# The attention stage of a fused layer: GpSimd adds the probability tiles, the ring grows to twelve, maxima go over 1024 columns

**Trace summary.** The page is one execution under the profiler, slowest core; times in us unless marked ns, Lnnn a source line. Parts: engine busy times, 40 slices in busy tenths (PEclk is TensorE's granted clock), DMA queues, the critical chain, the costliest instruction groups (busy, mean ns, idle before and its releaser), DMA issues. The chain is left out here.

```text
span 961.0 us, 19638 instructions
## 1 busy us (share of the span) xinstructions
PE 834.8 (87%) x5787; PEld 347.9 (36%) x5787; DVE 640.5 (67%) x1258; ACT 439.4 (46%) x906; POOL 290.3 (30%) x211
## 2 busy tenths in 40 slices
PE   2577774999999999999999999999995756999996
PEld 1344430222222222222222222222223546888885
DVE  4769836877777777777777777777713773555553
ACT  1557650355555555555555555555560113434332
POOL 1012234132423324233242342432422402323322
PEclk9779995799999999999999999999997857999998
DMA  8458522211111111111111211211004422122110
GB/s 316 159 170 272 171 89 66 56 51 51 46 37 53 50 51 36 45 52 35 57 44 31 67 36 32 67 33 51 28 28 127 139 45 56 45 66 67 52 54 13
DMA packets 53823, 70.65 MB, mean 74 GB/s; under 512 B 11020, under 2 KB 46800, under 8 KB 51600
## 3 DMA queue, kind: packets, MB, share of 16 engines
q1 hardware_dynamic: 40080, 45.10, 15.3%
q10 hardware_dynamic: 10752, 16.78, 5.5%
q0 software_dynamic: 2944, 8.14, 3.0%
HBM read 55.24 MB, written 15.61 MB: 74 GB/s over the span
## 5 line engine op out<-in xcount | busy, mean ns | idle before, releaser
L747 DVE TENSOR_REDUCE max_part<-ps_m 128x1 f32<-128x512 f32 x512 | 331.8, 683 | 107.4 <-PE ps_m L623 105.6
L730 ACT ACTIVATE p_ring<-ps_e 128x512 f32<-128x512 f32 x512 | 281.5, 595 | 264.3 <-PE ps_e L677 264.2
L623 PE MATMUL ps_m<-k_st,q_st 96*128 (+1 forms) x512 | 203.3, 398 | 31.1 <-DVE max_part L747 17.2
L607 POOL TENSOR_SCALAR stage<-stage 128x1024 f32<-128x1024 f32 x32 | 88.6, 2769 | 357.0 <-DMA stage<-in_W 357.0
L677 PE MATMUL ps_e<-q_st,k_st 98*128 98x512 f16 x512 | 196.1, 387 | 0.0
L644 PE MATMUL ps_o<-p_ring,v_head 128*32 128x512 f32 x1024 | 136.4, 605 | 0.0
L653 PE MATMUL ps_d<-p_ring,ones_b 128*32 128x512 f32 x1024 | 136.3, 604 | 0.0
L677 PEld LDWEIGHTS ps_e<-q_st,k_st 98*128 (+1 forms) x512 | 49.0, 97 | 218.0 <-issue 100.4
L1281 ACT ACTIVATE hid<-ps_h,b_b 128x128 f32<-128x128 f32 x184 | 52.5, 369 | 86.5 <-DVE b_b L1299 52.1
L623 PEld LDWEIGHTS ps_m<-k_st,q_st 96*128 96x128 f16 x512 | 50.4, 99 | 90.3 <-DVE max_part L747 55.0
L1220 PE MATMUL ps_h<-th,w1h 128*128 128x128 f16 x368 | 60.9, 229 | 5.0 <-DVE tl L1293 3.3
(11 more groups left out here) (191 smaller groups left out, 1003.4 us busy)
## 6 DMA issues: line engine op xcount, KB each, us to landing
adj_b<-in_adj SPq DMA_DIRECT2D x16, 1024.0 KB, 5.2
stage<-in_W ACTq DMA_DIRECT2D x32, 512.0 KB, 3.4
k_st<-kh_scratch SPq DMA_DIRECT2D x24, 128.0 KB, 2.4
q_st<-qh_scratch SPq DMA_DIRECT2D x96, 32.0 KB, 1.7
x_all<-in_x SPq DMA_DIRECT2D x4, 512.0 KB, 6.1
hx_scratch<-x_b SPq DMA_DIRECT2D x16, 128.0 KB, 3.8
xn_scratch<-xn_b SPq DMA_DIRECT2D x16, 128.0 KB, 1.7
qh_scratch<-qk SPq DMA_DIRECT2D x16, 128.0 KB, 1.9
```

The source lines that it names most:

```text
L607: nc.gpsimd.tensor_scalar(raw, raw, WS, None, ALU.mult).then_inc(w_step, 1)
L623: nc.tensor.matmul(ps_m[j % 2][:, :], q_st[0:QW, c, (j // NG) * P:(j // NG + 1) * P], k_st[0:QW, par, (j % NG) * GW:(j % NG + 1) * GW].rea ...
L730: nc.scalar.activation(p_ring[:, j % PR, :], ps_e[j % 2][:, :], ACT.Exp, scale=SCALE / MS).then_inc(probs_ready, 1)
L747: nc.vector.tensor_reduce(max_part[:, i:i + 1], ps_m[i % 2][:, :], AX.X, ALU.max).then_inc(piece_max[i % 2], 1)
```

**Timings so far.**

- time, median of 3 runs: 966.76 us (961.49 to 967.75)
- the profiled execution's own time: 962.77 us
- its span: 961.0 us
- busy: PE, DVE, ACT, POOL: 834.8, 640.5, 439.4, 290.3 us
- window 300 to 600 us, busy: PE, DVE, ACT, POOL: 291.4, 228.0, 160.9, 100.9 us
- maxima, L747: 512 times, 683 ns
- exponentials, L730: 512 times, 595 ns
- GpSimd scaling of a weight piece, L607: 32 times, 2769 ns

**Reference program.**

```python
q = (x @ Wq + bq).reshape(b, s, H, HD)
k = (x @ Wk + bk).reshape(b, s, H, HD)
v = (x @ Wv + bv).reshape(b, s, H, HD)
scores = jnp.einsum('bqhd,bkhd->bhqk', q, k) / jnp.sqrt(jnp.float32(HD))
attn = jax.nn.softmax(scores, axis=-1)
o = jnp.einsum('bhqk,bkhd->bqhd', attn, v).reshape(b, s, d) @ Wo + bo
```

**Patch.**

- GpSimd adds the four tiles of a ring group in pairs: one instruction of 1024 columns for each group, giving two tiles (pair_sum). TensorE's matmuls with ones read these, so a unit has 8 of them in place of 16.
- The ring has twelve tiles, three groups. It is free when the values matmuls and GpSimd's adds are done.
- The values are read from v_all in place; DVE's copy of a head's values goes.
- A maximum goes over 1024 columns in two banks; ps_s and ps_r now lie in ps_d's bank.
- ScalarE takes the copy of the sums from DVE, and the weights' first float16 part from GpSimd. The weight loads move from ScalarE's queue to SP's, and their buffer from two to one.
- The sum over the strips is 4 matmuls of 256 columns in place of 8 of 128.
- All 32 units are written out in place of a loop over heads.

```diff
-    PIECES = NT
+    PAIRS = NT // 2
     GROUPS = NT // KG
+    RING = 3
...
-        p_ring = sb("p_ring", [P, PR, GW])
-        stage = sb("stage", [P, 2, FF])
-        max_part = sb("max_part", [P, PIECES])
+        p_ring = sb("p_ring", [P, RING, KG, GW])
+        pair_sum = sb("pair_sum", [P, 2, 2, GW])
+        stage = sb("stage", [P, FF])
+        max_part = sb("max_part", [P, PAIRS])
...
-        v_head = sb("v_head", [P, 2, NT, HD])
...
-        o_raw, d_raw = sb("o_raw", [P, GW]), sb("d_raw", [P, GW])
+        od_raw = sb("od_raw", [P, GT, 2, P])
         inv, o_unit = sb("inv", [P, P]), T["o_unit"]
-        ps_m = [ctx.enter_context(nc.psum_tensor(f"ps_m{n}", [P, 512], F32)) for n in range(2)]
-        ps_e = [ctx.enter_context(nc.psum_tensor(f"ps_e{n}", [P, 512], F32)) for n in range(2)]
-        ps_o = ctx.enter_context(nc.psum_tensor("ps_o", [P, 512], F32))
-        ps_d = ctx.enter_context(nc.psum_tensor("ps_d", [P, 512], F32))
-        ps_s = ctx.enter_context(nc.psum_tensor("ps_s", [P, 512], F32))
-        ps_r = ctx.enter_context(nc.psum_tensor("ps_r", [P, 512], F32))
+        ps_m = [ps(f"ps_m{n}", [P, 2, 512]) for n in range(2)]
+        ps_e = [ps(f"ps_e{n}", [P, 512]) for n in range(2)]
+        ps_o, ps_d = ps("ps_o", [P, 512]), ps("ps_d", [P, 512])
+        ps_s, ps_r = ps_d[:, 0:2 * P], ps_d[0:GT, 2 * P:3 * P]
...
-            with pool.Fori(0, E) as e:
...
-                    nc.gpsimd.tensor_scalar(raw, raw, WS, None, ALU.mult).then_inc(w_step, 1)
-                    pool.wait_ge(w_step, 1)
-                    nc.gpsimd.tensor_copy(hi, raw).then_inc(w_step, 1)
-                    pool.wait_ge(w_step, 2)
-                    pool.sem_clear(w_step)
-                    nc.gpsimd.tensor_tensor(lo, raw, hi, ALU.subtract).then_inc(w_split, 1)
+            def scale_weights(u):
+                pool.wait_ge(w_loaded, 16 * (u + 1))
+                nc.gpsimd.tensor_scalar(stage[:, :], stage[:, :], WS, 1.0, ALU.mult, ALU.mult).then_inc(w_scaled, 1)
+            def add_pairs(u, g):
+                n = GROUPS * u + g
+                pool.wait_ge(probs_ready, KG * (n + 1))
+                if g % 2 == 0 and n:
+                    pool.wait_ge(sums_done, n // 2)
+                tiles = p_ring[:, n % RING, :, :]
+                nc.gpsimd.tensor_tensor(pair_sum[:, g % 2, :, :], tiles[:, 0:2, :], tiles[:, 2:4, :], ALU.add).then_inc(pairs_added, 1)
+            scale_weights(0)
+            for u in range(UNITS):
+                add_pairs(u, 0)
+                add_pairs(u, 1)
+                hi, lo = halves(u)
+                pool.wait_ge(w_hi, u + 1)
+                nc.gpsimd.tensor_tensor(lo, stage[:, :], hi, ALU.subtract).then_inc(w_split, 1)
+                add_pairs(u, 2)
+                add_pairs(u, 3)
+                if u + 1 < UNITS:
+                    scale_weights(u + 1)
...
-            def sums(b, n, g):
-                if g == 0:
-                    ge(pe, d_copied, b, n, 1, 0)
+            def sums(u, half):
+                if half == 0:
+                    if u:
+                        pe.wait_ge(o_normed, u)
+                    pe.wait_ge(row_ready, min(u + 2, UNITS))
+                pe.wait_ge(pairs_added, GROUPS * u + 2 * half + 2)
                 for i in range(KG):
-                    m = nc.tensor.matmul(ps_d[i * HD:(i + 1) * HD, :], ones[:, :], p_ring[:, (KG * g + i) % PR, :],
-                                         start=g == 0, stop=g == GROUPS - 1, skip_group_check=True)
+                    m = nc.tensor.matmul(ps_d[i * HD:(i + 1) * HD, :], ones[:, :], pair_sum[:, i // 2, i % 2, :],
+                                         start=half == 0, stop=half == 1, skip_group_check=True)
                 m.then_inc(sums_done, 1)
...
                 for g in range(GT):
-                    nc.tensor.matmul(ps_s[g * HD:(g + 1) * HD, 0:P], add_up[:, :], o_raw[:, g * P:(g + 1) * P],
-                                     start=True, stop=True, skip_group_check=True)
-                for g in range(GT):
-                    m = nc.tensor.matmul(ps_s[g * HD:(g + 1) * HD, P:2 * P], add_up[:, :], d_raw[:, g * P:(g + 1) * P],
+                    m = nc.tensor.matmul(ps_s[g * HD:(g + 1) * HD, :], add_up[:, :],
+                                         od_raw[:, g, :, :].rearrange("p a q -> p (a q)"),
                                          start=True, stop=True, skip_group_check=True)
                 m.then_inc(added_up, 1)
...
+            for u in range(UNITS):
+                head, c = u // NG, u % NG
+                for j in range(NT):
+                    n = NT * u + j
+                    if j == 0:
+                        pe.wait_ge(row_in[c], 32 * (head + 1))
+                    if n >= 2:
+                        pe.wait_ge(probs_ready, n - 1)
+                    nc.tensor.matmul(ps_e[j % 2][:, :], k_st[0:QM, head % 2, j * P:(j + 1) * P], q_st[0:QM, c, :],
+                                     start=True, stop=True).then_inc(scores_done, 1)
+                    if u + 2 < UNITS:
+                        piece_of_maxima(u + 2, j)
+                    if j == 1 and u:
+                        values(u - 1, GROUPS - 1)
+                    if j in (5, 9, 13):
+                        values(u, j // KG - 1)
+                    if j == 5 and u:
+                        sums(u - 1, 1)
+                    if j == 13:
+                        sums(u, 0)
+                    if j == 8:
+                        if u + 1 < UNITS:
+                            turn_maxima(u + 1)
+                        if u:
+                            over_column_tiles(u - 1)
+            values(UNITS - 1, GROUPS - 1)
+            sums(UNITS - 1, 1)
+            over_column_tiles(UNITS - 1)
...
+            def copy_sums(u):
+                act.wait_ge(sums_done, 2 * (u + 1))
+                nc.scalar.activation(od_raw[:, :, 1, :], ps_d[:, :].rearrange("p (g q) -> p g q", g=GT),
+                                     ACT.Copy).then_inc(d_copied, 1)
+            def weights_hi(u):
+                act.wait_ge(w_scaled, u + 1)
+                nc.scalar.activation(halves(u)[0], stage[:, :], ACT.Copy).then_inc(w_hi, 1)
+            for u in range(UNITS):
                 for j in range(NT):
-                    ge(act, scores_done, b, n, NT, j + 1)
-                    if j % KG == 0:
-                        ge(act, sums_done, b, n, GROUPS, j // KG - 1)
-                    nc.scalar.activation(p_ring[:, j % PR, :], ps_e[j % 2][:, :], ACT.Exp,
+                    n = GROUPS * u + j // KG
+                    act.wait_ge(scores_done, NT * u + j + 1)
+                    if j % KG == 0 and n >= RING:
+                        act.wait_ge(values_done, n - RING + 1)
+                        act.wait_ge(pairs_added, n - RING + 1)
+                    nc.scalar.activation(p_ring[:, n % RING, j % KG, :], ps_e[j % 2][:, :], ACT.Exp,
                                          scale=SCALE / MS).then_inc(probs_ready, 1)
-                    if j == 1 and not first(b, n):
-                        copy_values(b, n - 1)
-                    if j == 8 and exists(b, n + 1):
-                        load_weights(b, n + 1)
-            load_weights(0, 0)
-            over_units(act, step)
-            copy_values(H - 1, NG - 1)
+                    if j == 2 and u:
+                        copy_values(u - 1)
+                    if j == 6 and u:
+                        copy_sums(u - 1)
+                    if j == 7:
+                        weights_hi(u)
+            copy_values(UNITS - 1)
+            copy_sums(UNITS - 1)
...
-                nc.vector.tensor_reduce(max_part[:, i:i + 1], ps_m[i % 2][:, :], AX.X, ALU.max).then_inc(piece_max[i % 2], 1)
+                nc.vector.tensor_reduce(max_part[:, i:i + 1], ps_m[i % 2][:, :, :].rearrange("p a k -> p (a k)"), AX.X,
+                                        ALU.max).then_inc(pair_max, 1)
...
-            def copy_head(head, which):
-                nc.vector.tensor_scalar(v_head[:, which, :, :],
-                                        v_all[:, :, bass.ds(head, 1), :].rearrange("p t a d -> p t (a d)"),
-                                        1.0, None, ALU.mult).then_inc(v_ready, 1)
...
```

More of the change, by code:

```diff
@@ L501, in phase_attend @@
         k_in, k_const = sem("k_in"), sem("k_const")
-        piece_done, piece_max = sem("piece_done"), [sem(f"piece_max{n}") for n in range(2)]
-        max_ready, max_turned, row_ready = sem("max_ready"), sem("max_turned"), sem("row_ready")
+        pair_done, pair_max = sem("pair_done"), sem("pair_max")
+        max_ready, max_turned, row_hi, row_ready = sem("max_ready"), sem("max_turned"), sem("row_hi"), sem("row_ready")
         scores_done, probs_ready = sem("scores_done"), sem("probs_ready")
-        values_done, sums_done = sem("values_done"), sem("sums_done")
@@ L525, in over_units, with halves @@
[L525 to L537, removed]
         w1 = dr["W1"].rearrange("e (c p) f -> c p e f", p=P)
```

(206 more changed lines are left out.)

83 lines of the change are left out of this document (36 added, 47 removed).

**Effect.** New time over old: 0.947, so faster.

The changed kernel takes 913.77 us (median of 4 runs, 913.21 to 916.09), the kernel before 966.59 us (4 runs, 961.49 to 967.75): a ratio of 0.947, 95% interval 0.943 to 0.951, so 52.8 us less. The time lies inside the range of the prediction and 16 us under its likeliest case.

The account below looks back on a forecast made before the run. The prediction took TensorE and ScalarE together to bound the attention stage; 1.0 us saved a unit, 32 us in all, plus some 4 us in the prologue, gave 930 us, range 903 to 953.

Parts of the forecast that it names:

- likeliest case: The whole kernel was predicted to take 930 us.
- Two blocks of sums fewer a unit: Attention stage, TensorE: two blocks of sums a unit instead of four, 2.0 us less, 64 us over 32 units.
- Half of that is given back: Attention units: with two score tiles in flight and ScalarE idle during blocks, 1.0 us a unit is saved, not 2.0.
- 16.25 us a unit: Attention stage: predicted period of a 16-tile unit, from 8.1 us each half; 1.0 us saved, 32 us in all.
- The walk: Attention stage: following the handoffs between engines through a unit of the changed kernel, giving 8.1 us for each half unit.
- the run around tile 7: Attention unit, tiles without a block: ScalarE has some 3.8 us of work against 1.8 us of TensorE's matmuls.
- 930 us: Predicted time of the whole changed kernel, range 903 to 953 us; faster by over 1% given 0.87.
- The prologue saves about 4 us: Prologue: two head copies gone and wider maxima save some 4 us.
- GpSimd's chain of 13.4 us a unit: Attention units, GpSimd: four adds of 2.13 us and the scaling of 2.77 us included, 13.4 us fits inside the period.
- The slower case: Attention units: GpSimd adds of 2.8 us each make 17.6 us a unit, about 977 us; slower by over 1%, chance 0.07.
- the 1.5 us of handoffs: Attention units, GpSimd: handoff time counted in the 17.6 us a unit that would make the kernel slower.
- ScalarE's weight cast, estimated at 0.9 us: Run around tile 7: the new cast takes ScalarE about 0.9 us, estimated from 595 ns for 512 columns.

**Why the prediction was right in direction and short in size.**

The main causes, stated outright: the changed kernel is 52.8 us faster because TensorE, the engine that sets the attention stage, was freed of two things. It multiplies half as many tiles with ones for the softmax's sums: with GpSimd's adds undone alone the kernel took 944.9 us against 913.8, so this part is worth 31 us. And its maxima matmuls have four PSUM banks ahead of DVE in place of two: with two banks, 512 columns each, it took 952.6 us, worth 39 us, and with four banks of the same width 911.7 us, so the banks count and not the width. With both undone it took 978.5 us, 65 us above the changed kernel and 12 to 13 above the kernel before: the rest of the change costs that much, in the order of blocks that this kernel has. No run parted that cost further.

For a unit of 16 tiles, which went from 17.22 to 15.49 us, the starts of TensorE's matmuls give the account. The blocks of values and sums take 2.6 us less: two blocks of 1.09 us fewer, and two pairs that stand one behind the other. Waits for DVE's maxima take 0.7 us less, and waits for ScalarE's exponentials 1.5 us more: 1.8 us saved, near the 1.73 measured. So in the kernel before the wait for DVE cost some 21 us over 30 units; the 39 us are what two banks would cost in the changed order, where no block of sums runs beside DVE's division.

Point by point:

- *Two blocks of sums fewer a unit, about 1.0 us each, 2.0 us off TensorE.* Right: a block alone costs 1.09 us, one behind another 0.86.
- *Half of that is given back, since only two score tiles are in flight and ScalarE starves or lags between blocks.* The mechanism is right, and so is the size: the adds alone give 1.10 us a unit of about 2, and TensorE loses 1.5 us a unit ahead of its scores where the kernel before lost nothing. Moving one ScalarE copy by a tile gave back 0.23 us a unit, 7 of the 13.6 us by which that kernel was faster.
- *16.25 us a unit by walking the handoffs, 32 us saved in all.* The step that failed. It was 15.49 us, so 1.73 us a unit were saved and not 1.0. The walk put 2.1 us for each of a unit's two double blocks (sums right behind values), which took 1.95: 0.3 us together. It put 0.51 us from a score to its exponential, which took 0.42 (407.33 to 407.75 us); in the kernel before both values occur. And it took the run around tile 7 for the one where ScalarE lags by 2 us; TensorE lost 0.2 us there, ahead of tile 8, and 0.7 us ahead of tiles 4 and 5, behind ScalarE's copy of the values' sums, which the prediction does not name. How the 16.25 us were made up is not on record, so 0.5 us of the miss cannot be put down to single steps.
- *The gain was booked to the blocks alone.* The missing term. The kernel before lost time to DVE: behind its division, DVE let the maxima matmuls wait for a bank. The walk was never held against the 17.2 us measured of the kernel before, which shows it: eight times two tiles and a block of four matmuls are 15.8 us there, the transposed maxima and the sum over the strips 0.8, and 0.6 us are left, the wait for DVE. The prediction counted the wider maxima only in the prologue, and their banks are worth 39 us.
- *930 us.* That the time came within 16 us of it is in part luck: neither the 39 us of the banks nor the 12 to 13 us that the rest of the change costs were in the sum, and they offset each other in part.
- *The prologue saves about 4 us through two head copies and wider maxima.* From DVE's first reduction to the first exponential it took 19.7 us after and 23.1 before, 3.4 us less. The cause is again the banks and not the width: with 512 columns it took 23.0 us with two banks and 19.2 with four. What the head copies gave is not shown: the first reduction starts at 154.5 us before and at 154.6 us after, but between 150.7 and 153.4 us in the six other kernels that lack these copies.
- *GpSimd's chain of 13.4 us a unit fits in the period.* Right, with other terms: adds of 2.35 us and not 2.13, scaling of 1.04 us and not 2.77, 4 x 2.35 + 2.13 + 1.04 = 12.6 us. Even with the scaling back at 2.77 us the time was 910.6 us. The slower case, with adds of 2.8 us, did not occur, and no row shows the 1.5 us of handoffs in its price: GpSimd's idle time, 3.1 us a unit, is a wait for TensorE.
- *ScalarE's weight cast, estimated at 0.9 us, delays the run around tile 7.* It took 1.07 us, and TensorE's block of values behind tile 9 covers it.
- Not foreseen: the two last units and the finish grew by 5.9 us. The last sums wait 2.3 us for GpSimd's adds, and TensorE then runs at the lower granted clock (0.50) up to the end. With the adds undone the stretch is 2.1 us shorter and the clock stays at 1.00. The other 3.8 us fit the 4.4 us for which scores wait there for ScalarE, which now has the sums copy (0.59 us) and the weight cast (1.07 us) as well; that was not tried apart.

**What to carry to other kernels.**

Before a new schedule is walked through, walk the old one with the same numbers and hold it against its measured period: what is left over is a wait that the change may remove or deepen. When an engine works in order, a buffer that is short for one stretch (here two banks while DVE divides for 1.25 us) stalls everything behind it, and two more banks can be worth more than the busy time that a change saves. Work taken off the bounding engine comes back as waits where it used to cover another engine's latency, so look next at what that other engine does in the idle stretches.

**What the runs showed of the hardware that was not expected.**

- GpSimd's tensor_scalar over 128x1024 float32 takes 2.77 us with one operation and 1.04 us with two (the second a multiplication by 1.0), with nothing else changed: 2771 against 1043 ns. The Trainium skill, "GPSIMD Engine Reference", section "4.1 Engine selection", says that one-input operations run roughly at line rate. The trace agrees for two operations, with about one column a nanosecond, and not for one, with 2.7 ns a column.
- GpSimd's add of float32 tiles takes 2.35 us, its subtraction of a float16 tile from a float32 one into float16, of the same 128x1024, 2.13 us.
- A group of four float32 matmuls of 512 columns in the four column strips costs 1.09 us between float16 matmuls and 0.86 us behind another such group.
- Behind 2.3 us in which TensorE stood idle at the end of the attention stage, its granted clock fell from 1.00 to 0.50, the lower of its two levels (1.2 GHz), and a block of sums took 1.79 us in place of 1.04.
